# Spreading softmax sums by one single-precision multiplication, not by two of half precision

## What was changed

`sum_split` and its two halves are gone: `spread_sum` multiplies `prob_sum` itself, in single precision, by 32 columns of ones of single precision, so that each of its four blocks takes one multiplication where it took two. Beside that, work at the start and the end changes its place. At the start, the first weights of the values are loaded and split apart from those of queries and keys; the projections of keys and queries of pair 1 go pass by pass between the tiles of maxima; the values of pair 1 are projected within pair 0, after step 7. At the end, the last `spread_sum` comes after the projection of the pair before, and some additions and transposes are reordered.

```diff
+        ones_wide = sb("ones_wide", [128, 32], F32)
...
             load_x(0)
+            sp.dma_start(w0_stage[:, 2, :], w_v[:, 0:128]).then_inc(w0v_loaded, 16)
...
-            for k, w in enumerate((w_q, w_k, w_v)):
+            for k, w in enumerate((w_q, w_k)):
                 act.dma_start(w0_stage[:, k, :], w[:, 0:128]).then_inc(w0_loaded, 16)
...
-            def split_sum(q, c, last=False):
-
-                act.wait_ge(summed, q.times(2 * ADDS, (c + 1) * ADDS))
-                if last:
-                    act.wait_ge(summed_late, (c + 1) * ADDS)
-                if not q.begin:
-                    act.wait_ge(sum_spread, q.times(1))
-                act.activation(sum_split[:, 0, c, :, :], prob_sum[q.parity][:, c, :, :], ACT.Copy).then_inc(sum_high, 1)
...
             def spread_sum(q, dst):
 
-                pe.wait_ge(sum_high, q.times(2, 2))
-                pe.wait_ge(sum_low, q.times(2, 2))
-                for part in (1, 0):
-                    for c in range(2):
-                        for h in range(2):
-                            mm = pe.matmul(dst[SUM_ROWS[c][h], 0:GROUP], ones[:, 0:32], sum_split[:, part, c, h, :],
-                                           start=part == 1, stop=part == 0)
+                pe.wait_ge(summed, q.times(2 * ADDS, 2 * ADDS))
+                if q.number == LAST:
+                    pe.wait_ge(summed_late, 2 * ADDS)
+                for c in range(2):
+                    for h in range(2):
+                        mm = pe.matmul(dst[SUM_ROWS[c][h], 0:GROUP], ones_wide[:, :], prob_sum[q.parity][:, c, h, :],
+                                       start=True, stop=True)
                 mm.then_inc(sum_spread, 1)
...
-            for m in range(6):
+            w1 = w_split[:, 1, :, :]
+            for m in range(HALF):
                 max_tiles(start, m, True)
-            pe.wait_ge(w_high, 1)
-            pe.wait_ge(w_low, 1)
-            pe.wait_ge(k_low, 1)
-            project(w_split[:, 1, :, :], x0, 1, ring_of("K"), k_proj)
-            for m in range(6, HALF):
-                max_tiles(start, m, True)
+                if m == 4:
+                    pe.wait_ge(w_high, 1)
+                    pe.wait_ge(w_low, 1)
+                    pe.wait_ge(k_low, 1)
+                if 4 <= m <= 6:
+                    project_pass(w1, x0, 1, ring_of("K"), m - 4, k_proj)
+                if m == 6:
+                    pe.wait_ge(w_high, 2)
+                    pe.wait_ge(w_low, 2)
+                    pe.wait_ge(q_low, 1)
+                    project_pass(w1, x0, 0, ring_of("Q"), 0, q_proj)
+            project_pass(w1, x0, 0, ring_of("Q"), 1, q_proj)
             turn_max(start, 0)
+            project_pass(w1, x0, 0, ring_of("Q"), 2, q_proj)
...
-            project(w_split[:, 1, :, :], x0, 0, ring_of("Q"), q_proj)
...
-            project_values(w_split[:, 1, :, :], x0, ring_of("V"))
...
+                    if step == SPREAD_AT and not behind:
+                        pe.wait_ge(w_high, 3)
+                        pe.wait_ge(w_low, 3)
+                        ring_free(p, "SPREAD", absent)
+                        project_values(w_n, x_n, ring_of("SPREAD"))
                     if step == SPREAD_AT and behind:
                         ring_free(p, "SPREAD", absent)
                         spread_sum(q, ring_of("SPREAD"))
...
                 gate_up(0, 0)
                 gate_up(0, 1)
+                project_o(end.step(-1), beside)
                 spread_sum(end, last_spread)
-                project_o(end.step(-1), beside)
                 pe.wait_ge(o_kept, 2 * PAIRS)
-                pe.wait_ge(sum_kept, PAIRS)
                 gate_up(0, 2)
...
-            def split_sum(q, c):
-
-                dve.wait_ge(sum_high, q.times(2, c + 1))
-                dve.tensor_tensor(sum_split[:, 1, c, :, :], prob_sum[q.parity][:, c, :, :], sum_split[:, 0, c, :, :],
-                                  ALU.subtract).then_inc(sum_low, 1)
...
             for m in range(HALF):
                 max_tiles(start, m)
                 if m == 3:
                     part_k(start, head_k)
+                if m == 5:
+                    part_q(start, head_q)
             join_max(start, 0, True)
-            part_q(start, head_q)
```

More of the change, by code:

```diff
@@ L80, in attention_ffn_program @@
         prob_sum = [sb(f"prob_sum{s}", [128, 2, 2, GROUP], F32) for s in range(2)]
-        sum_split = sb("sum_split", [128, 2, 2, 2, GROUP], F16)
         o_raw = [sb(f"o_raw{s}", [128, S], F32) for s in range(2)]
@@ L167, in attention_ffn_program @@
         w0_low = sem("w0_low")
+        w0v_loaded = sem("w0v_loaded")
         w_scaled = sem("w_scaled")
@@ L191, in attention_ffn_program @@
         summed_late = sem("summed_late")
-        sum_high = sem("sum_high")
-        sum_low = sem("sum_low")
         sum_spread = sem("sum_spread")
@@ L445, in _ @@
             pool.memset(ones[:, :], 1.0).then_inc(consts, 1)
+            pool.memset(ones_wide[:, :], 1.0).then_inc(consts, 1)
             pool.memset(minus_half[:, :, :], -0.5).then_inc(consts, 1)
@@ L475, in pair @@
                         if kt == 1 and behind == 2:
-                            pool.wait_ge(sum_low, p.times(2, -2))
+                            pool.wait_ge(sum_spread, p.times(1, -1))
                         if kt == 1:
@@ L525, in groups @@
                         rstd_of(GROUPS - 2, 2, 0)
-            pool.wait_ge(consts, 6)
+            pool.wait_ge(consts, 7)
             over_pairs(pool, pair, lambda p: pair(p, 2, True))
@@ L610, in _ @@
             start = Pair(act, 0, 0)
-            act.wait_ge(w0_loaded, 48)
-            act.activation(w_split[:, 0, 0::2, :], w0_stage, ACT.Copy, scale=W_SCALE).then_inc(w0_high, 1)
+            act.wait_ge(w0_loaded, 32)
+            act.activation(w_split[:, 0, 0:4:2, :], w0_stage[:, 0:2, :], ACT.Copy, scale=W_SCALE).then_inc(w0_high, 1)
             split_x(0)
+            act.wait_ge(w0v_loaded, 16)
+            act.activation(w_split[:, 0, 4, :], w0_stage[:, 2, :], ACT.Copy, scale=W_SCALE).then_inc(w0_high, 1)
             keep_q(start, head_q)
@@ L635, in pair @@
                         keep_max_rows(start, 0)
-                        keep_v(start, head_v, True)
                     keep_q(n, ring_of("Q"))
                     if first:
+                        keep_v(start, head_v, True)
                         keep_ffn()
-                    keep_v(n, ring_of("V"), first)
+                    if not first:
+                        keep_v(n, ring_of("V"))
                 if last:
@@ L644, in pair @@
                     exp(p, step, first, last)
-                    if step == 7 and behind:
-                        split_sum(q, 1)
                     if step == 7:
@@ L650, in pair @@
                         split_x(p.number)
-                    if step == STEPS - 1 and not last:
-                        split_sum(p, 0)
                     if step == SPREAD_AT and prepared == 1:
@@ L660, in pair @@
                         keep_o(p, 0, behind < 2)
+                    if step == SPREAD_AT and first:
+                        keep_v(n, ring_of("SPREAD"), True)
                     if step == SPREAD_AT and behind:
@@ L666, in pair @@
                     keep_max_rows(n, 0)
-                if last:
-                    split_sum(p, 0, True)
-                    split_sum(p, 1, True)
                 keep_o(p, 1, False)
@@ L738, in project, with project_pass @@
             def project(w, x_hl, k, dst, done):
-                for t, (wp, xp) in enumerate(((2 * k, 1), (2 * k + 1, 0), (2 * k, 0))):
-                    for c in range(2):
-                        mm = pe.matmul(dst[:, c * 512:(c + 1) * 512], w[:, wp, :], x_hl[:, xp, c * 512:(c + 1) * 512],
-                                       start=t == 0, stop=t == 2)
-                mm.then_inc(done, 1)
+                for t in range(3):
+                    project_pass(w, x_hl, k, dst, t, done)
+            def project_pass(w, x_hl, k, dst, t, done):
+                wp, xp = ((2 * k, 1), (2 * k + 1, 0), (2 * k, 0))[t]
+                for c in range(2):
+                    mm = pe.matmul(dst[:, c * 512:(c + 1) * 512], w[:, wp, :], x_hl[:, xp, c * 512:(c + 1) * 512],
+                                   start=t == 0, stop=t == 2)
+                if t == 2:
+                    mm.then_inc(done, 1)
             def project_values(w, x_hl, dst):
@@ L763, in ring_free @@
                     pe.wait_ge(v_kept, n.times(1, 1))
+                elif before == "SPREAD" and p.begin:
+                    pe.wait_ge(v_kept, 2)
                 elif before == "SPREAD":
@@ L884, in _ @@
             pe.wait_ge(k_high, 1)
-            for m in range(6):
+            w1 = w_split[:, 1, :, :]
+            for m in range(HALF):
                 max_tiles(start, m, True)
-            pe.wait_ge(w_high, 1)
-            pe.wait_ge(w_low, 1)
-            pe.wait_ge(k_low, 1)
-            project(w_split[:, 1, :, :], x0, 1, ring_of("K"), k_proj)
```

(42 more changed lines are left out.)

## What the kernel has to compute

```python
# x: 4 x 1024 x 128, 16 heads of 64
q, k, v = split_heads(x @ w_q), split_heads(x @ w_k), split_heads(x @ w_v)
attn = softmax(einsum('bnqd,bnkd->bnqk', q, k) * 64 ** -0.5)
o = merge_heads(einsum('bnqk,bnkd->bnqd', attn, v))
y = layernorm(o @ w_proj + b_proj + x) * ln_gamma + ln_beta
x = layernorm(x + y)
h = silu(x @ (w_gate / 127).T) * (x @ (w_up / 127).T)
out = layernorm(x + h @ (w_down / 127).T)
```

## Where the time went without the edit

| | before |
|---|---|
| median of 3 runs (lowest to highest) | 1323.87 us (1323.82 to 1324.35) |
| profiled execution, its own time | 1324.02 us |
| its span | 1322.2 us |
| TensorE busy | 1290.9 us, 98% of the span |
| TensorE busy, last of 40 slices | 7 tenths |
| GpSimd busy | 1179.8 us, 89% |
| VectorE busy | 1055.7 us, 80% |
| ScalarE busy | 825.0 us, 62% |
| chain that ended last | TensorE 91%, VectorE 4% |

### Its profile

The page is one execution under the profiler, slowest core; times in us unless marked ns, Lnnn a source line. Parts: engine busy times, 40 slices in busy tenths (PEclk is TensorE's granted clock), DMA queues, the critical chain, the costliest instruction groups (busy, mean ns, idle before and its releaser), DMA issues.

```text
span 1322.2 us, 24089 instructions
## 1 busy us (share of the span) xinstructions
PE 1290.9 (98%) x9561; PEld 570.3 (43%) x9561; DVE 1055.7 (80%) x1065; ACT 825.0 (62%) x977; POOL 1179.8 (89%) x542
## 2 busy tenths in 40 slices
PE   5999999999999999999999999999999999999997
PEld 2434444434444443444444434444443444443365
DVE  4667888887788888887787798878778888787865
ACT  4665665666557656675665667566656765566554
POOL 5898899999999999999999999999999999999732
PEclk7999999999999999999999999999999999999999
DMA  4000000000000000000000000000000000000011
GB/s 141 3 10 11 19 20 20 20 18 14 8 19 20 20 20 19 18 4 19 20 19 20 20 20 17 4 19 19 20 20 19 18 11 12 19 19 19 20 42 41
DMA packets 40448, 27.84 MB, mean 21 GB/s; under 512 B 21904, under 2 KB 35856, under 8 KB 40336
## 3 DMA queue, kind: packets, MB, share of 16 engines
q1 hardware_dynamic: 39904, 26.10, 7.6%
q10 hardware_dynamic: 432, 0.20, 0.1%
HBM read 23.53 MB, written 2.36 MB: 20 GB/s over the span
## 4 chain that ended last, share of the span: by engine, by line
PE 91%; DVE 4%; issue 1%; ACT 1%; DMA 1%; POOL 0%; SPq 0%; ACTq 0%; POOLq 0%; DVEq 0%
PE ps L842 32%; PE ps L822 24%; PE ps L802 9%; PE ps L827 8%; PE ps L742 6%; PE ps L861 4%; PE ps L749 3%; PE ps L853 1%; DVE prob_sum L1180 1%; PE ps L985 1%; DVE tile_max L1053 1%; DMA sum_t<-row_sum 1%; PE ps L976 1%; DVE parts L1201 1%; DMA o_norm<-in_L_attn_w_v_dram 0%
## 5 line engine op out<-in xcount | busy, mean ns | idle before, releaser
L482 POOL TENSOR_TENSOR prob_sum<-prob_sum,probs 128x1024 f32<-128x1024 f32 (+1 forms) x384 | 978.5, 2548 | 54.8 <-POOL prob_sum L482 0.9
L1053 DVE TENSOR_REDUCE tile_max<-ps 128x2 f32<-128x1024 f32 x512 | 586.0, 1213 | 88.0 <-PE ps L802 86.8
L586 ACT ACTIVATE probs<-ps 128x1024 f32<-128x1024 f32 x512 | 524.0, 1024 | 53.1 <-PE ps L827 28.4
L842 PE MATMUL ps<-probs,v_slot 128*64 128x512 f32 x2048 | 457.2, 595 | 0.0
L842 PEld LDWEIGHTS ps<-probs,v_slot 128*64 128x64 f32 x2048 | 164.8, 137 | 243.6 <-issue 223.1
L802 PE MATMUL ps<-k_hi,q_hi 64*128 64x512 f16 x1024 | 196.2, 380 | 7.2 <-DVE tile_max L1053 4.1
L822 PE MATMUL ps<-q_hi,k_hi 64*128 64x512 f16 x1024 | 194.5, 376 | 0.7 <-ACT probs L586 0.7
L822 PE MATMUL ps<-q_lo,k_hi 64*128 64x512 f16 x1024 | 194.3, 376 | 0.0
L827 PE MATMUL ps<-m_tile,ones 64*128 64x512 f16 x1024 | 194.3, 376 | 0.0
L822 PE MATMUL ps<-q_hi,k_lo 64*128 64x512 f16 x1024 | 194.3, 376 | 0.0
L593 ACT ACTIVATE o_raw<-ps 128x512 f32<-128x512 f32 x64 | 38.2, 598 | 234.3 <-PE ps L842 234.3
(11 more groups left out here) (98 smaller groups left out, 915.7 us busy)
## 6 DMA issues: line engine op xcount, KB each, us to landing
row_inv<-inv_dram SPq DMA_DIRECT2D x64, 256.0 KB, 3.9
x_tok<-in_L_attn_x_dram SPq DMA_DIRECT2D x4, 512.0 KB, 8.3
m_tile<-max_rows SPq DMA_DIRECT2D x128, 1.0 KB
wp_slot<-in_L_attn_w_proj_dram SPq DMA_DIRECT2D x32, 64.0 KB, 1.9
sum_t<-row_sum SPq DMA_DIRECT2D x128, 2.0 KB, 1.8
out_dram<-x_split SPq DMA_DIRECT2D x7, 256.0 KB, 2.3
probs<-in_L_attn_w_k_dram SPq DMA_DIRECT2D x1, 512.0 KB, 5.7
probs<-in_L_attn_w_q_dram SPq DMA_DIRECT2D x1, 512.0 KB, 6.4
```

Of the source, the lines that this page charges most:

```text
L482: pool.tensor_tensor(tot, a, probs[:, kt, heads, :], ALU.add).then_inc(summed, 1)
L586: act.activation(probs[:, step % KT, :, :], ring_of(f"S{step}").rearrange("p (h n) -> p h n", h=2), ACT.Exp).then_inc(exped, 1)
L842: mm = pe.matmul(o_ps[c][ROWS[h], :], v_slot[p.parity][:, kt, ROWS[h]], probs[:, kt, h, :], start=kt == 0, stop=kt == KT - 1)
L1053: dve.tensor_reduce(tile_max[m // HALF][:, at // 2::KT // 2, at % 2], couple_of(m).rearrange("p (h n) -> p h n", h=2), AX_X, ALU.max).then ...
```

## Expected

TensorE was taken to bound the kernel, busy 1290.9 of 1322.2 us. 1324 + 14 for the spreads - 3 at the start - 2 at the end gave about 1333 us, range 1326 to 1347.

## Measured

Change in run time: +0.81%.

The changed kernel takes 1334.53 us (median of 4 runs, 1333.82 to 1335.53) against 1323.84 us before: a ratio of 1.0081, 95% interval 1.0069 to 1.0094. It is slower by 10.7 us. The profiled executions differ by 9.8 us, 1333.82 against 1324.02 us, and their spans by as much, 1332.0 against 1322.2 us; the profiled execution of the changed kernel is the shortest of its four.

What follows compares the result with a forecast made beforehand.

Steps and rivals of the forecast that it cites:

- The prediction's largest term: Each pair's spread of the sums on TensorE: four single-precision multiplications side by side take 0.98 us, 0.43 us more, 14 us over 32 pairs.
- the alternative that the prediction priced at about 1.8 us and 1363 us: In each spread only two multiplications run at once, as in the weighing: about 1.8 us, kernel near 1363 us; no separate chance.
- the savings alone: Strongest opposing case: extra passes hide at the weighing's tail, the chain of sums bounds the end: 1318 us; no separate chance.
- exposed loading: In each spread on TensorE, 0.12 us of loading beside the passes, taken as the same before and after.
- the work taken from VectorE and ScalarE: Some 6 us a pair between them; the 2.19 us subtraction lies beside TensorE's weighing, so its saving shortens nothing mid-kernel.
- The 3 us put on the start: At the start, second query projection passes fill TensorE's waits of about 0.5 us for the maxima; with earlier weights, 3 us saved.
- the second query projection: At the start, 2.77 us of TensorE work after the maxima, whose passes now go into the gaps between them.
- the 2 us at the end: At the end, sums reach the last normalization without three splitting steps; TensorE seven tenths busy, so some 2 us back.

## Review

### Why the prediction was right, and where two of its steps were not

The main cause of the outcome is the single-precision multiplication on TensorE, the engine that is busy for 98% of the span. A spread of the sums holds it for 0.99 us where two half-precision multiplications in each column group held it for 0.55 us, and 32 spreads make 14.4 us. With this spread put alone into the kernel before, the kernel took 1337.28 us, 13.7 us more than the kernel before beside it; with the halves put back into the changed kernel it took 1320.48 us, 14.05 us less than the changed one.

The prediction's largest term, 0.43 us a spread and 14 us in all, was right in its size and its reason. It took the price of single precision from the weighing of the values, which runs two heads side by side in 0.89 us, and supposed that four narrower multiplications in four column groups would take no longer than two wide ones. With the four put into two groups the spread took 1.84 us and the kernel 1360.6 us; that is the alternative that the prediction priced at about 1.8 us and 1363 us, and it did not happen in the changed kernel. (Two side sums were off: with the 5 us of savings at the start and the end that the main sum takes off, 1363 us would be about 1359 us, and the savings alone give 1319 us, not 1318 us.)

The sizes fit a count of passes. In these traces TensorE starts one half-precision tile of 512 columns 0.215 us after another. By that step 0.99 us is four passes and 0.13 us, 0.55 us was two passes and 0.12 us, and a second multiplication in the same column group added 0.85 us, four passes again; the 0.12 to 0.13 us that the prediction called exposed loading was not taken apart by any run. Of the Trainium skill, the page "TensorEngine Tiling (Array Packing)", section "Available Configurations", lists four tiles of 128 rows by 32 columns; the traces agree, 0.99 us with four groups in use against 1.84 us with two. Of the Trainium skill, the page "FP8 and Floating Point Precision", section "TensorE Precision Notes", states that true single precision takes four passes through the array; the traces agree with it by the 0.85 us for one more multiplication.

That the work taken from VectorE and ScalarE would shorten nothing in the middle of the kernel was right. With both halves still made and not used, VectorE worked 165.7 us longer and ScalarE 60.3 us, and the kernel took 1337.22 us against 1337.28 us without them.

The 3 us put on the start, for projections moved into TensorE's waits, was one of the two steps that missed: the size was about twice too large, although the profiled pair of executions seems to bear it out, with the first spread 2.70 us earlier. This timeline of the start is of the kernel before:

```profile
26.82 0.31 PE L808 MATMUL ps<-neg_ident,max 128*64 128x128 f16 x1 [2.23 <-DVE max L1063]
27.07 2.74 PE L749 MATMUL ps<-w_split,x_split 128*128 128x128 f16 x24
...
35.36 0.39 PE L802 MATMUL ps<-k_hi,q_hi 64*128 64x512 f16 x2 [0.32 <-ACT wd_t L625]
```

And this one of the changed kernel:

```profile
25.33 0.60 PE L737 MATMUL ps<-x_split,w_split 128*128 128x512 f16 x2
26.93 0.24 PE L806 MATMUL ps<-neg_ident,max 128*64 128x128 f16 x1 [0.99 <-DVE max L1069]
27.11 0.60 PE L737 MATMUL ps<-x_split,w_split 128*128 128x512 f16 x2
27.55 1.50 PE L745 MATMUL ps<-w_split,x_split 128*128 128x128 f16 x24
...
31.40 0.39 PE L800 MATMUL ps<-k_hi,q_hi 64*128 64x512 f16 x2 [0.69 <-ACT wd_t L619]
```

Pair 0 begins 3.96 us earlier, and the value projection that moved into it takes about 1.5 us of that back. But the first value projection took 2.74 us in one and 1.50 us in the other, for the same 24 multiplications: TensorE's granted clock differs there. Over 25 to 30 us, before and then after (the columns are the length, the busy us of TensorE's multiplications, its weight loads, VectorE, ScalarE and GpSimd, each with its instructions, then the granted clock, the DMA share and GB/s):

```profile
25.00:30.00 5.00, 3.18 (x27) 3.06 (x28) 4.00 (x5) 0.42 (x2) 5.00 (x3) 0.50 0.00 0
```

```profile
25.00:30.00 5.00, 3.72 (x38) 2.45 (x37) 3.84 (x5) 2.33 (x4) 5.00 (x3) 1.00 0.00 0
```

The clock was 0.50, the 1.2 GHz level, in one and 1.00, the 2.4 GHz level, in the other. In the kernel before TensorE had stood still for 2.23 us just ahead; in the changed one projections filled most of that stretch, and the wait left was 0.99 us. The other traces go the same way. Over 25 to 30 us the clock was 0.50 in all three kernels with the old start (the kernel before, and the same with the single-precision spread, without and with the halves still made), and 1.00, 1.00 and 0.80 in the three with the new start (the changed kernel, the same with the halves put back, and with two column groups). So an earlier return of the clock came with the new start; which of its moves brings it, no run shows.

The prediction had read 2.77 us for the second query projection, and that was its price at 0.50. In the kernel before with the single-precision spread alone, the start is as old, but the clock was back by then, 1.00 from 30.47 us on, and the same six multiplications took 1.46 us:

```profile
30.47 1.46 PE L725 MATMUL ps<-x_split,w_split 128*128 128x512 f16 x6
```

The moment at which the clock rises also varies between kernels that start alike: over 30 to 35 us it was 0.70, 0.98 and 0.80 in the three with the old start. The first spread starts at 89.44, 88.36 and 88.73 us in the three with the old start and at 86.74, 87.54 and 88.13 us in the three with the new one. By their means, 88.84 and 87.47 us, the new start is worth 1.4 us, an estimate from one trace of each kernel, and about half of what the prediction gave it.

The step that failed in its reason is the one behind the 2 us at the end: that the sums reach the last normalization without three splitting steps. The last pair did give back 1.6 us and the stretch behind it 1.1 us, 2.7 us in all. But the splitting's part is small. With the single-precision spread alone in the old order, and 0.45 us taken off for each spread, only 0.9 us came back: 0.2 us between the 30th and the 31st spread and 0.7 us from there to the end. The latter is the 0.71 us for which TensorE had waited for the last subtraction in the kernel before, and no longer did:

```profile
1252.88 0.62 PE L853 MATMUL ps<-sum_split,ones 128*32 128x512 f16 x8 [0.71 <-DVE sum_split L1075]
```

The rest came from the order. With the halves put back and the new order kept, 2.1 us came back with all the splitting in place: the stretch from the 30th to the 31st spread was 36.33 us against 37.78 us before, and the one from there to the end 88.10 us against 88.74 us. (The wait for the last subtraction was 0.20 us there, so the two parts overlap and add up to a little more than the 2.7 us.) In the kernel before, the last pair begins like this on TensorE:

```profile
1213.03 2.02 PE L861 MATMUL ps<-wp_slot,o_norm 128*128 128x128 f32 x16 [0.93 <-DVE o_norm L1084]
1214.89 0.60 PE L964 MATMUL ps<-ident,y_tok 128*128 128x128 f32 x4
...
1217.06 0.39 PE L802 MATMUL ps<-k_hi,q_hi 64*128 64x512 f16 x2 [1.57 <-DVE k_hi L1224]
```

In the changed kernel the transposes (of `y_tok`) come ahead of the projection, in the time in which TensorE had waited for `o_norm`, and VectorE's part of them ahead of its addition:

```profile
1223.68 0.66 PE L969 MATMUL ps<-ident,y_tok 128*128 128x128 f32 x4
1224.45 2.05 PE L859 MATMUL ps<-wp_slot,o_norm 128*128 128x128 f32 x16
...
1227.91 0.39 PE L800 MATMUL ps<-k_hi,q_hi 64*128 64x512 f16 x2 [0.22 <-DVE y_tok L1089]
```

The waits of 0.93 and 1.57 us shrink to one of 0.22 us. That the forecast total of 1333 us came so near the measured 1334.53 us is in part luck: a start worth some 1.6 us less than said was partly made up by an end worth 0.7 us more than said, for another reason.

What stays open is 0.8 us in some pairs at the bounds of batches, for example 39.23 us after against 38.48 us before where most pairs differ by 0.45 us. The same 29 pairs, less 0.45 us for each longer spread, were 0.6 us longer than before with the halves put back, 0.8 us longer with the single-precision spread and the halves still made, and 0.2 us shorter with that spread alone. That ties it to no one part of the change.

### What to carry to other kernels

Where TensorE is busy throughout, work taken from the other engines is worth what TensorE waited for it, and that can be read before any change: the removed splitting was 6 us a pair, TensorE waited 0.7 us for it in the whole kernel, and 0.9 us came back. Price a change of precision in passes over the columns of the fullest column group, from a row of the same precision in the same trace, and not in the number of instructions: half as many multiplications took 0.45 us longer. When a change bundles a costly part with useful reorderings, time each part alone: here the reorderings without the new spread are 3.1 us faster than the kernel before.

### What the runs showed of the hardware beyond that

GpSimd got faster when VectorE had less to do beside it. These are the groups of GpSimd's additions in the kernel before with the single-precision spread, first with the halves still made and not used, then with them not made (mean ns behind the busy time):

```profile
L485 POOL TENSOR_TENSOR prob_sum<-prob_sum,probs 128x1024 f32<-128x1024 f32 x374 | 964.1, 2578 | 54.0 <-POOL prob_sum L485 1.4 <-ACT probs L589 0.4
```

```profile
L481 POOL TENSOR_TENSOR prob_sum<-prob_sum,probs 128x1024 f32<-128x1024 f32 x374 | 913.2, 2442 | 54.0 <-POOL prob_sum L481 1.8
```

The same 374 additions take 2442 ns each in place of 2578 ns. In the first of the two traces the 75 additions that overlap one of VectorE's subtractions (and not its multiplication into `o_norm`) took 2725 ns on average, and the 32 that overlap ScalarE's part of the splitting but neither of these two took 2363 ns, so it is VectorE's part that matters. VectorE's multiplication into `o_norm`, unchanged too, took 3263 ns in the one and 2267 ns in the other. Of the Trainium skill, the page "GPSIMD Engine Reference", section "Specifications", states that GpSimd shares its SBUF interfaces with VectorE, with contention where VectorE's instruction has two SBUF inputs; these rows agree with it, since the subtraction that was taken away and the multiplication into `o_norm` are both of that kind. None of it moved the time of the kernel, 1337.22 us against 1337.28 us, as neither engine sets the pace here.
